# Moving work of a selective scan from VectorE to GpSimd and TensorE, and a new order of TensorE's matmuls

**Trace summary.** How to read it: one execution, slowest core, us unless ns; L and a number is a source line. 1 busy time by engine, 2 the same in 40 slices (tenths; PEclk the granted TensorE clock), 3 DMA queues, 4 the chain that set the end, 5 groups by cost and what they waited for, 6 DMA issues and landing times.

```text
span 481.3 us, 4113 instructions
## 1 busy us (share of the span) xinstructions
PE 318.6 (66%) x1128; PEld 169.5 (35%) x1128; DVE 344.0 (71%) x611; ACT 184.6 (38%) x240; POOL 307.0 (64%) x204
## 2 busy tenths in 40 slices
PE   0299543788489686797858976784400899999900
PEld 0155211233124232232322423342400588778700
DVE  6677769899999999999999899679660122231115
ACT  1024583348328383383832832044110232333102
POOL 5769505999469895798947987325775044554432
PEclk9999875799889997998967989789555699999975
DMA  4503569907963079820797200020111143443035
GB/s 97 100 11 150 248 146 307 373 13 209 310 235 87 0 183 287 283 87 0 185 313 254 90 0 0 0 88 29 56 41 44 33 124 90 122 123 96 17 108 160
DMA packets 41465, 61.36 MB, mean 127 GB/s; under 512 B 7730, under 2 KB 17515, under 8 KB 41190
## 3 DMA queue, kind: packets, MB, share of 16 engines
q1 hardware_dynamic: 38630, 56.58, 38.5%
q0 software_dynamic: 2816, 4.57, 3.3%
HBM read 51.30 MB, written 11.08 MB: 130 GB/s over the span
## 4 chain that ended last, share of the span: by engine, by line
DVE 36%; PE 22%; issue 18%; POOL 7%; DMA 7%; ACT 6%; SPq 1%; DVEq 0%; POOLq 0%; PEldq 0%; ACTq 0%
PE ps L1044 21%; DVE h_ring L976 19%; DVE ps L963 5%; POOL x_rows L485 4%; DMA big<-in_W 3%; POOL big L421 2%; ACT a_ring L660 2%; DVE tok L785 1%; DVE h_ring L1031 1%; DMA a_ring<-y_tok 1%; DVE split L829 1%; ACT ps L660 1%; ACT L603 1%; DVE ps L835 1%; DVE du L937 1%
## 5 line engine op out<-in xcount | busy, mean ns | idle before, releaser
L461 POOL TENSOR_TENSOR g_ring<-h_ring,big 128x1024 f32<-128x1024 f32 x64 | 153.7, 2414 | 73.0 <-DVE h_ring L976 47.2
L1044 PE MATMUL ps<-g_ring,ident 128*128 128x512 f32 x256 | 138.6, 674 | 0.9 <-POOL g_ring L461 0.6
L976 DVE TENSOR_TENSOR_SCAN h_ring<-a_ring,ps 128x1024 f32<-128x1024 f32 x52 | 116.9, 2274 | 7.2 <-issue 6.8
L1044 PE MATMUL ps<-split,sel 96*128 96x512 bf16 (+1 forms) x136 | 47.0, 413 | 64.4 <-DVE h_ring L976 60.7
L1044 PE MATMUL ps<-big 128*128 128x128 f32 (+1 forms) x448 | 76.3, 328 | 3.5 <-DMA big<-in_W 1.3
L1044 PEld LDWEIGHTS ps<-g_ring,ident 128*128 128x128 f32 x256 | 55.0, 217 | 58.8 <-issue 51.9
L497 POOL DMA_INDIRECT y_tok<-big,dest_i x40 | 38.9, 972 | 54.2 <-DVE big L1014 43.5
L660 ACT ACTIVATE a_ring<-dt,negA 128x1024 f32<-128x1024 f32 x52 | 56.9, 1138 | 33.4 <-DVE du L937 21.7
L1044 PEld LDWEIGHTS ps<-big 128*128 128x128 f32 x448 | 60.2, 195 | 17.1 <-issue 6.3
L963 DVE TENSOR_TENSOR ps<-du,ps 128x1024 f32<-128x1024 f32 x52 | 62.0, 1213 | 1.7 <-PE ps L1044 1.5
L681 ACT ACTIVATE big<-ps,b_sb 128x640 f32<-128x640 f32 x32 | 25.4, 795 | 75.5 <-PE ps L1044 75.5
(11 more groups left out here) (167 smaller groups left out, 354.3 us busy)
## 6 DMA issues: line engine op xcount, KB each, us to landing
big<-c_dram SPq DMA_DIRECT2D x64, 512.0 KB, 8.9
big<-b_dram SPq DMA_DIRECT2D x24, 256.0 KB, 8.9
big<-in_W SPq DMA_DIRECT2D x16, 256.0 KB, 3.2
x_rows<-big SPq DMA_DIRECT2D x1, 2600.0 KB, 9.6
big<-x_rows SPq DMA_DIRECT2D x8, 325.0 KB, 3.2
y_tok<-big SPq DMA_DIRECT2D x1, 2048.0 KB, 14.0
a_ring<-y_tok SPq DMA_DIRECT2D x8, 256.0 KB, 4.7
out<-h_ring SPq DMA_DIRECT2D x4, 256.0 KB, 2.5
```

Of the source, the lines that this page charges most:

```text
L461: v.tensor_tensor(g_ring[:, n % GU, :], h_ring[:, n % GU, :], big[:, u % CR, :], ALU.mult)\
L976: v.tensor_tensor_scan(h_ring[:, n % GU, :], a_, u_, 0.0, ALU.mult, ALU.add).then_inc(scanned, 1)
L1044: return v.matmul(out_ap, lhsT, rhs, start=start, stop=stop)
```

**Timings so far.**

- median of 3 executions: 483.92 us (480.78 to 484.55)
- the profiled execution: time: 483.07 us
- its span in the trace: 481.3 us
- VectorE (DVE) busy: 344.0 us, 71%
- TensorE (PE) busy: 318.6 us, 66%
- GpSimd (POOL) busy: 307.0 us, 64%
- ScalarE (ACT) busy: 184.6 us, 38%
- VectorE's share of the chain that ended last: 36%
- TensorE's share of it: 22%

**Task.**

```python
h_in = x                                   # 4 x 512 tokens, D = 128 channels, N = 16 states
for i in range(N_LAYERS):                  # 2
    A  = -jnp.exp(A_log[i])
    Bm = h_in @ W_B[i] + b_B[i]
    Cm = h_in @ W_C[i] + b_C[i]
    dt = jax.nn.softplus(h_in @ W_dt[i] + b_dt[i])
    a  = jnp.exp(dt[..., None] * A)
    u  = (dt * h_in)[..., None] * Bm[:, :, None, :]
    _, h = jax.lax.associative_scan(_combine, (a, u), axis=1)
    y  = jnp.einsum('bln,bldn->bld', Cm, h) + D_skip[i] * h_in
    y  = jax.nn.gelu(y) @ W_mix[i] + b_mix[i]
    h_in = h_in + layernorm(y) * ln_g[i] + ln_b[i]
```

**Modification.** VectorE gives three things to GpSimd: the product du for phases 1 to 3 (now `input_step`), the last term of the bf16 split of B for those phases (`last_part`), and, by a fourth POOLED unit, one more product of du and B per phase. The POOLED units are now 3, 6, 9 and 11. The skip term D*x is no longer made by ScalarE and added by GpSimd to one unit's product: TensorE adds it to the sum in PSUM with a diagonal matrix. The logarithm of the next phase's dt goes to PSUM. TensorE's loop runs over pairs of units: the spread rows of the next pair stand around the first half of a sum, and the sums are two units behind instead of three. The places of the pieces of other phases change with it.

```diff
@@ -63,7 +63,7 @@
     NPH = NL * NSEQ
     GU = 4
     CR = NS - 4
-    POOLED = (5, 9, 13)
+    POOLED = (3, 6, 9, 11)
     SPREAD = [n for n in range(NS) if n not in POOLED]
     NU = len(SPREAD)
     NQ = NS // GU
@@ -106,6 +106,7 @@
         one_col = sb("one_col", [P, 1])
         tokw = sb("tokw", [P, ET, D])
         negA = sb("negA", [P, NL, NS])
+        dskip = sb("dskip", [P, NL, P])
 
         wbc = sb("wbc", [P, NL, NSPLIT, P])
         bbc = sb("bbc", [P, NL])
...
@@ -223,7 +224,7 @@
         rows_in = [sem(f"rows_in{i}") for i in range(2)]
         rows_out, outputs_free = sem("rows_out"), sem("outputs_free")
         b_in = [sem(f"b_in{i}") for i in range(len(POOLED))]
-        pool_u_ready = sem("pool_u_ready")
+        pool_u_ready, dskip_ready, dt_sum = sem("pool_u_ready"), sem("dskip_ready"), sem("dt_sum")
         got = [sem(f"got{g}") for g in range(NG)]
         block = ctx.enter_context(nc.Block())
@@ -278,15 +279,14 @@
         HID_RING, OUT_RING = 2, 2
 
 
-        Y_LAG = 3
-        SKIP_UNIT = 2
-        PE_POST = (7, 7, 10, 10)
-        PE_PREP = (18, 19, 22, 23)
-        ACT_POST = (4, 6, 8)
-        ACT_PREP = (12, 13, 15)
-        DVE_POST = (7, 8)
-        DVE_PREP = (11, 12, 14)
-        PE_ROUTER = (21, 31, 31)
+        PE_POST = ((1, 1), (1, 1), (2, 1), (2, 1))
+        PE_PREP = ((4, 0), (4, 0), (4, 1), (4, 1))
+        ACT_POST = (5, 7, 9)
+        ACT_PREP = (12, 14, 14)
+        DVE_POST = (7, 7)
+        DVE_PREP = (10, 12)
+        POOL_PREP = (11, 12)
+        PE_ROUTER = ((5, 1), (7, 1), (7, 1))
         ACT_ROUTER = (14, 14)
         DVE_ROUTER = (12, 12)
@@ -443,12 +443,17 @@
             v.iota(iota_e[:, :], [[1, NE]], 0, 0, allow_small_or_imprecise_dtypes=True)
             v.iota(iota_cap[:, :], [[CAP, NE]], 0, 0, allow_small_or_imprecise_dtypes=True).then_inc(consts_ready, 1)
 
-            def add_skip(p):
-
-                pool.wait_ge(skip_ready, p + 1)
-                pool.wait_ge(g_ready, H_RING + NS * p + SKIP_UNIT + 1)
-                slot_ = g_ring[:, SKIP_UNIT % GU, :]
-                v.tensor_tensor(slot_, slot_, bc[:, :], ALU.add).then_inc(skip_added, 1)
+            def last_part(p):
+                pool.wait_ge(split_second, p + 1)
+                pool.wait_ge(g_ready, H_RING + NS * (p - 1) + POOL_PREP[0] + 1)
+                v.tensor_tensor(split[p % 2][64:96, 0:HALF], rest[64:96, 0:HALF], part[64:96, 0:HALF], ALU.subtract)\
+                    .then_inc(split_ready, 1)
+                pool.wait_ge(split_ready, 2 * (p + 1))
+
+            def input_step(p):
+
+                pool.wait_ge(dt_sum, p + 1)
+                v.tensor_tensor(du[:, p % 2, :], dt[:, p % 2, :], h_in(p), ALU.mult).then_inc(dt_ready, 1)
 
             pool.sem_inc(g_ready, H_RING)
             for p in range(NPH):
@@ -470,8 +475,10 @@
                     product(n)
                     if n + 3 in POOLED:
                         step_product(POOLED.index(n + 3))
-                    if n == SKIP_UNIT + 1:
-                        add_skip(p)
+                    if p + 1 < NPH and n == POOL_PREP[0]:
+                        last_part(p + 1)
+                    if p + 1 < NPH and n == POOL_PREP[1]:
+                        input_step(p + 1)
 
             pool.wait_ge(g_ready, H_RING + NS * NPH)
             v.iota(z2[:, :, D], [[P, NT]], -FAR, 1, allow_small_or_imprecise_dtypes=True).then_inc(origin_ready, 1)
@@ -512,6 +519,10 @@
             act.wait_ge(weights_in, 16 * N_LOADS)
             own.link(v.activation(negA[:, :, :], negA[:, :, :], ACT.Exp))
             v.activation(negA[:, :, :], negA[:, :, :], ACT.Copy, scale=-1.0).then_inc(negA_ready, 1)
+            act.wait_ge(ident_ready, 1)
+            for l in range(NL):
+                last = v.activation(dskip[:, l, :], ident[:, :], ACT.Copy, scale=cols[:, 1, l:l + 1])
+            last.then_inc(dskip_ready, 1)
 
             def reciprocal_root(dst, var, tmp):
@@ -569,7 +580,8 @@
             def log_part(p):
                 own.need(own.count)
                 own.link(v.activation(work[:, 0, :], work[:, 0, :], ACT.Exp, scale=-1.0))
-                v.activation(work[:, 0, :], work[:, 0, :], ACT.Ln, bias=one_col[:, :]).then_inc(dt_parts, 1)
+                v.activation(two_banks(p) if p else work[:, 0, :], work[:, 0, :], ACT.Ln, bias=one_col[:, :])\
+                    .then_inc(dt_parts, 1)
 
             def softplus_parts(p):
                 abs_and_relu(p)
@@ -579,7 +591,7 @@
                 l = p // NSEQ
                 act.wait_ge(bc_psum, p + 1)
                 if p > 0:
-                    act.wait_ge(skip_added, p)
+                    act.wait_ge(c_stored, 32 * p)
                 v.activation(bc[:, 0:HALF], bc_banks(p), ACT.Identity, bias=bbc[:, l:l + 1]).then_inc(bc_ready, 1)
                 v.activation(split[p % 2][:, 0:HALF], bc_banks(p)[0:96, :], ACT.Identity, bias=bbc[0:96, l:l + 1])\
                     .then_inc(bc_ready, 1)
@@ -589,15 +601,8 @@
                 v.activation(part[64:96, 0:HALF], rest[64:96, 0:HALF], ACT.Copy).then_inc(split_second, 1)
                 v.activation(split[p % 2][32:64, 0:HALF], rest[32:64, 0:HALF], ACT.Copy).then_inc(split_ready, 1)
 
-            def skip(p):
-
-                act.wait_ge(c_stored, 32 * (p + 1))
-                act.wait_ge(split_ready, 2 * (p + 1))
-                v.activation(bc[:, :], h_in(p), ACT.Copy, scale=cols[:, 1, p // NSEQ:p // NSEQ + 1])\
-                    .then_inc(skip_ready, 1)
-
             def gelu(p, h=None):
-                act.wait_ge(y_ready, p + 1)
+                act.wait_ge(y_added, G_RING + NS * (p + 1))
                 v.activation(part_of(work[:, 0, :], h), part_of(two_banks(p), h), ACT.Gelu).then_inc(gelu_done, 1)
                 if h != 0:
                     v.preload_act_table_set("natural_log_exp_and_others")
@@ -638,8 +643,7 @@
             for g in range(NG - 2, NG):
                 copy_hT(g)
             for p in range(NPH):
-                skip(p)
-                act.wait_ge(dt_ready, p + 1)
+                act.wait_ge(dt_sum, p + 1)
                 pieces = {}
                 if p > 0:
                     for n, piece in zip(ACT_POST, (gelu, centre, root)):
@@ -933,8 +937,11 @@
 
                 dve.wait_ge(relu_done, p + 1)
                 dve.wait_ge(dt_parts, p + 1)
-                own.link(v.tensor_tensor(dt[:, p % 2, :], work[:, 0, :], work[:, 1, :], ALU.add))
-                v.tensor_tensor(du[:, p % 2, :], dt[:, p % 2, :], h_in(p), ALU.mult).then_inc(dt_ready, 1)
+                v.tensor_tensor(dt[:, p % 2, :], two_banks(p) if p else work[:, 0, :], work[:, 1, :], ALU.add)\
+                    .then_inc(dt_sum, 1)
+                if p == 0:
+                    dve.wait_ge(dt_sum, 1)
+                    v.tensor_tensor(du[:, p, :], dt[:, p, :], h_in(p), ALU.mult).then_inc(dt_ready, 1)
 
             first_rest(0)
             second_rest(0)
@@ -954,7 +961,7 @@
                     pieces.setdefault(DVE_ROUTER[0], []).append(lambda: [decoded(g) for g in range(NG // 2)])
                     pieces.setdefault(DVE_ROUTER[1], []).append(lambda: [normalise(g) for g in range(NG // 2)])
                 if p + 1 < NPH:
-                    for n, piece in zip(DVE_PREP, (first_rest, second_rest, step_size)):
+                    for n, piece in zip(DVE_PREP, (first_rest, step_size)):
                         pieces.setdefault(n, []).append(lambda piece=piece: piece(p + 1))
                 for n0 in range(0, NS, 2):
                     for n in range(n0, n0 + 2):
@@ -1043,12 +1050,6 @@
             def mm(out_ap, lhsT, rhs, start=True, stop=True):
                 return v.matmul(out_ap, lhsT, rhs, start=start, stop=stop)
 
-            def wide(out_ap, lhsT, rhs, start=True, stop=True):
-                for o, r in zip(halves(out_ap), halves(rhs)):
-                    last = mm(o, lhsT, r, start, stop)
-                return last
-
-
             pe.wait_ge(weights_in, 16 * N_LOADS)
             pe.wait_ge(filled, 1)
             mm(bank(7)[:, 0:NL], mean_w[:, :], cols[:, 2, :]).then_inc(bmix_mean, 1)
@@ -1137,17 +1138,18 @@
                     last = mm(bank(2 * r + h), sel[0:96, NS * h + n, :], split[p % 2][:, 0:HALF])
                 last.then_inc(b_ready, 1)
 
-            def add_y(p, n):
-
+            def add_y_half(u, h):
+                p, n = divmod(u, NS)
+                if h == 0:
+                    if n == 0:
+                        pe.wait_ge(dt_sum, p + 1)
+                    pe.wait_ge(g_ready, H_RING + u + 1)
+                half = mm(halves(two_banks(p))[h], ident[:, :], halves(g_ring[:, n % GU, :])[h], n == 0, n == NS - 1)
+                if h == 1:
+                    half.then_inc(y_added, 1)
                 if n == 0:
-                    pe.wait_ge(dt_parts, p + 1)
-                pe.wait_ge(g_ready, H_RING + NS * p + n + 1)
-                if n == SKIP_UNIT:
-                    pe.wait_ge(skip_added, p + 1)
```

(65 more changed lines are left out.)

**After the run.** The edit saved 1.2% of the run time.

The changed kernel takes 476.93 us (median of four executions, 476.61 to 477.55) against 482.96 us before, measured alike: a ratio of 0.988, 95% interval 0.9835 to 0.9925. It is faster, by 6 us and not by the 17 that were forecast, and lies at the very edge of the stated range.

What follows compares the result with a forecast made beforehand. VectorE was taken to set the time, about 54 us a phase after the change, with GpSimd just below at about 52.5. Sum: 483.9 - 19.4 (work leaving VectorE) + 2.5 (waits) = 467 us, range 459 to 477.

Steps and rivals of the forecast that it cites:

- What leaves VectorE: VectorE loses 6.05 us in each of the first three phases, 1.21 us in the last, 19.4 us in all.
- The price of du on VectorE: On VectorE, each du leaving is counted at 3.25 us, where dt from like operands takes 1.20.
- The step that failed: Work leaving VectorE shortens the middle phases until another engine has no slack; about 2.5 us charged for waits, mostly phase 0.
- GpSimd as the danger: GpSimd's in-order waits, 5 to 6 us per phase, lift its 52.5 past 58; about 488 us; slower by over 1%: 0.08.
- TensorE's new order: On TensorE, sending a pair's second spread row ahead of most sums shortens VectorE's wait for it; no size given.
- Phase 0 and the last phase: About 2.5 us of waits charged, above all in phase 0; the last phase left at its 1.2 us gain.

**Why the prediction was right in direction and wrong in size.**

The kernel became faster, 482.96 to 476.93 us, where 467 with a range of 459 to 477 had been said; the gain was about a third of the one forecast, and the time was inside the range only at its very edge. The main cause of the missing part is a new wait that the change itself makes: in three of the four phases VectorE stands for 3.29 us until ScalarE has made the 1/sqrt(variance) of the phase before. With VectorE's use of that root moved behind one more unit, and nothing else altered, the changed kernel took 467.81 us, 9.1 us less, which is nearly the forecast. In its trace the four phases took 229.3 us, against 241.6 in the changed kernel and 246.5 before: a gain of 17.2 us where 16.9 had been forecast. That the whole kernel comes so near to 467 has chance in it as well, since phase 0 gained more than forecast and 3.3 us were lost outside the phases against the kernel before.

The account of the changed kernel, from its trace: VectorE's busy time in the four phases fell by 17.6 us (234.5 to 216.9). Against that stand 9.9 us of waits for the root, 3.3 us more of waits for TensorE's spread rows, 1.6 us for ScalarE's split terms and 0.8 us more at the router's work, while 2.8 us of old waits for ScalarE went away. That leaves 4.8 us; the phases gained 4.9.

**What leaves VectorE (right).** The prediction took 6.05 us off each of the first three phases. Phase 1 took 60.44 us before, of which VectorE waited about 0.7; after it took 59.52 with 5.58 us of waits (0.70 and 0.40 for TensorE's spread rows, 3.29 for the root, 1.19 for ScalarE's split terms). Its work therefore fell from 59.7 to 53.9 us, by 5.8. In phase 2 it fell by 5.1; there VectorE's first subtraction for the split of B took 1.57 us where it had taken 0.93.

**The price of du on VectorE (right).** The 3.25 us taken for one product, when a like sum takes 1.20, turned out to be a wait for GpSimd. The timeline of the kernel before, VectorE at the start and in phase 2, then GpSimd there:

```profile
69.34 1.22 DVE L937 TENSOR_TENSOR du<-dt,hT 128x1024 f32<-128x1024 f32 x1
...
243.03 1.20 DVE L936 TENSOR_TENSOR dt<-work 128x1024 f32<-128x1024 f32 x1
244.26 3.25 DVE L937 TENSOR_TENSOR du<-dt,hT 128x1024 f32<-128x1024 f32 x1
```

```profile
243.24 3.19 POOL L461 TENSOR_TENSOR g_ring<-h_ring,big 128x1024 f32<-128x1024 f32 x1 [2.12 <-DVE h_ring L976]
```

With GpSimd idle, at 69.34 us, the product took 1.22. At 244.26 it found a GpSimd product running until 246.43 and ended 1.08 us after that; in the two other phases where it took 3.25 us it ended 1.08 and 1.09 us after such a product. The Trainium skill, "SBUF — State Buffer", section "Who interferes with whom", says that a VectorE instruction with two SBUF inputs contends with a GpSimd instruction that reads SBUF, and that the later one blocks. These rows agree: 1.08 us after the product's end, against 1.22 us alone. GpSimd's product took 3.19 us itself, where the one after it took 2.36: it had begun while VectorE's sum dt, which has two inputs in SBUF too, was running.

**The step that failed.** The prediction said that what leaves VectorE shortens the phase until another engine has no slack left, and charged 2.5 us for all new waits, on GpSimd, mostly in phase 0. It compared the engines' sums of work and did not follow the altered tables that place the pieces of the phase before. The change moved ScalarE's root from behind the exponential of unit 8 to behind that of unit 9. Unit 9 is one whose exponential goes into PSUM, into banks that the scan of unit 7 must have left; so the root could begin only after that scan and one exponential more, and VectorE asked for it right after the same scan. 1.12 + 1.07 + 1.01 us on ScalarE, with what lies between, are the 3.29. TensorE had ended the variance sums at 148.06 us, 2.5 us before the logarithm began. So three waits of 3.29 us, 9.9 in all, stood where the prediction had put 2.5 for everything new. ScalarE was busy for only 31.70 of 61.00 us there: a share of 52% said nothing about it. The Trainium skill, "PSUM — Partial Sum Buffer", section "Engine vs sequencer instructions", says that ScalarE's queue is a strict first-in, first-out one; this trace agrees: ScalarE stood for 3.25 us at that exponential, and for the last 1.4 us of it, from 148.06 us on, the root's inputs were ready.

The order is the cause and no mere companion, as three runs show. In the kernel before, with only the root put behind unit 9, the same 3.29 us arose in three phases and the time went from about 483.5 to 495.58 us. In the changed kernel with the root put back behind unit 8, the wait fell to 0.86 us and the median to 473.51 us (470.26 in the traced execution). With VectorE asking later it vanished and the median was 467.81.

**GpSimd as the danger (wrong).** The strongest way to the slower side was seen in GpSimd, which would stand for others and hold the scans back. Its sum came out a little under the forecast (50 to 51 us a phase, 52.5 forecast), but it did not set the time: no scan of phases 1 and 2 waited for a product, and with its products of du and B halved (295.1 us busy instead of 313.1) the kernel took 482.73 us, no gain; the last phase, where nothing else changed, took 69.44 us either way.

**TensorE's new order (wrong).** The prediction said that sending the second spread row of a pair earlier shortens VectorE's wait for it. These waits grew, from 1.19, 0.29, 0 and 0 us in the four phases to 2.33, 1.10, 0.70 and 0.70 us. A wait of 0.70 us stays in every phase when VectorE asks for the root later; no run tried another order of the spread rows.

**Phase 0 and the last phase.** The 2.5 us of waits charged mostly to phase 0 were too many there: its gain was 4.7 us, with 2.33 us of waits for spread rows where 1.19 stood before. For the last phase 1.2 us of gain was forecast; it lost 1.9, because it has the 3.29 us too (a wait of 1.89 us that it had before is gone), a 0.70 us wait for a spread row, and 7.61 instead of 6.83 us ahead of its last scan, at the router's work.

**What to carry to other kernels.**

When an engine that was full has work taken off it, compare not only the engines' sums but follow the order of each engine at every handover that the change shifts: one instruction that must wait delays all behind it on its engine, also those whose inputs are ready, and an engine busy half the time can set the time in this way. A piece whose consumer is the bottleneck goes ahead of an instruction that waits for that same bottleneck, which here gave 3.4 us back by the median; or the consumer asks one unit later, which was worth 9.1 us for one altered pair of numbers. And an operation that takes 2.7 times as long as its like is worth a look at what runs beside it: here it was a wait for GpSimd, and taking the operation away freed the time that its row showed, not the time of its size.

**What the runs showed of the hardware.**

TensorE's granted clock fell after TensorE had stood. In the changed kernel it stands for 6.89 us in phase 1, until VectorE has done a scan that frees PSUM banks; VectorE's wait for the root and its work on the phase before come ahead of that scan. The matmuls after it are slow:

```profile
147.89 0.60 PE L1051 MATMUL ps<-split,sel 96*128 96x512 bf16 x2
...
158.82 1.04 PE L1051 MATMUL ps<-split,sel 96*128 96x512 bf16 x2 [6.89 <-DVE h_ring L983]
159.65 1.91 PE L1051 MATMUL ps<-g_ring,ident 128*128 128x512 f32 x2
161.35 2.90 PE L1051 MATMUL ps<-hT,wbc 128*128 128x512 f32 x4
```

Two spread matmuls take 1.04 us instead of 0.60, near the lower of the clock's two levels (1.2 and 2.4 GHz); the granted clock of 154 to 164 us was 0.66, and that of the two middle windows (126 to 187 and 187 to 247 us) 0.92 and 0.89. So the projection came late, and `first_rest`, VectorE's first subtraction for the split of B, waited 1.19 us for what ScalarE makes of it.

The wait for the root is only a part of this stand. With the root put back ahead of unit 9's exponential that wait was 0.86 us, but TensorE still stood for 4.46 us, its next pair was as slow, and `first_rest` waited 0.45 and 1.15 us in phases 1 and 2 (1.19 and 0.45 in the changed kernel):

```profile
155.77 1.04 PE L1051 MATMUL ps<-split,sel 96*128 96x512 bf16 x2 [4.46 <-DVE h_ring L983]
```

With VectorE's normalisation and residual moved behind the scan of unit 8, this scan came ahead of them, and TensorE stood for 0.98 us at the same place:

```profile
154.26 0.60 PE L1051 MATMUL ps<-split,sel 96*128 96x512 bf16 x2 [0.98 <-DVE h_ring L983]
```

TensorE's longest stand in the two middle phases was then about 2.2 us, the granted clock of both middle windows was 1.00, and the wait ahead of `first_rest` was gone. So that smaller wait goes with the place of the normalisation among the scans, and not with the wait for the root alone.
